# Chebyshev matrices fetched slot by slot instead of kept on chip

## The edit

Only a ring of two groups of rows is on chip in the first stage: row block 0 of all three matrices is loaded at the start into one half, and row block 1, then 2 to 7, into the other half, one per turn of the loop, each after the maxima of the block before are taken. Vs has a buffer of its own. In the second stage SyncE loads, in slot j, the column tile of slot j+1 (all three matrices, 128 x 3 x 8 x 128 float32) into one of two buffers, once the masks of slot j-1 have been taken, and `mask` reads it from there.

```diff
-            cheb = msb("cheb", [P, K, NT, N])
...
+                vstage = sb("v_stage", [P, NT, N])
+                cring = sb("cheb_rows", [P, 2, K, N])
...
-                        pool.dma_start(cheb[:, 1], a["vst"].rearrange("(t p) n -> p t n", p=P)).then_inc(s["vs"], 16)
-                        for k in (0, 2):
-                            pool.dma_start(cheb[:, k], a["cheb"][:, k]).then_inc(s["cheb"], 16)
+                        pool.dma_start(vstage[:, :, :], a["vst"].rearrange("(t p) n -> p t n", p=P)).then_inc(s["vs"], 16)
+                        pool.dma_start(cring[:, 0], a["cheb"][:, :, 1, :]).then_inc(s["cheb"], 16)
+                        pool.dma_start(cring[:, 1], a["cheb"][:, :, 0, :]).then_inc(s["cheb1"], 16)
...
                         x_low(1, 1)
-                        pool.wait_ge(s["vl"], NT)
-                        pool.dma_start(cheb[:, 1], a["cheb"][:, 1]).then_inc(s["cheb1"], 16)
                         with pool.Fori(1, B // 2 - 1) as d:
                             x_low(2 * d, 0)
                             x_low(2 * d + 1, 1)
                             pool.wait_ge(s["wmax"], d)
                             pool.dma_start(wstage[:, :], a["wt"].rearrange("(t p) o -> t p o", p=P)[d + 1]).then_inc(s["w"], 16)
+                            pool.wait_ge(s["chmax"], K * d)
+                            pool.dma_start(cring[:, 0], a["cheb"].rearrange("p k t n -> t p k n")[d + 1]).then_inc(s["cheb"], 16)
...
                         def cheb_max(k, d):
-                            dve.wait_ge(s["cheb1"] if k == 1 else s["cheb"], 16 if k == 1 else 16 * (K - 1))
-                            nc.vector.tensor_reduce(chmax[:, k, bass.ts(d, 1)], cheb[:, k, bass.ts(d, 1), :].rearrange("p a n -> p (a n)"),
-                                                    AX.X, ALU.max, apply_absolute_value=True).then_inc(s["chmax"], 1)
+                            if isinstance(d, int) and d == 0:
+                                dve.wait_ge(s["cheb1"], 16)
+                                nc.vector.tensor_reduce(chmax[:, k, 0:1], cring[:, 1, k, :],
+                                                        AX.X, ALU.max, apply_absolute_value=True).then_inc(s["chmax"], 1)
+                            else:
+                                dve.wait_ge(s["cheb"], 16 * d)
+                                nc.vector.tensor_reduce(chmax[:, k, bass.ts(d, 1)], cring[:, 0, k, :],
+                                                        AX.X, ALU.max, apply_absolute_value=True).then_inc(s["chmax"], 1)
...
+                ch = sb("cheb_tile", [P, 2, K, NT, P])
...
+                        def load_cheb(j):
+                            sp.dma_start(ch[:, j % 2], a["cheb"][:, :, :, j % NT * P:j % NT * P + P]).then_inc(s_ch[j % 2], 16)
...
                             load_bs(1)
+                            load_cheb(0)
...
                             if j == NT - 2 and not (isinstance(b, int) and b == B - 1):
                                 wait(sp, s_prod, 16 * b + 16)
                                 load_lr(b + 1)
+                            if not (isinstance(b, int) and b == B - 1 and j == NT - 1):
+                                wait(sp, s_pk, 24 * b + 3 * j)
+                                load_cheb(j + 1)
...
                             wait(dve, s_tr, n + 1)
+                            wait(dve, s_ch[j % 2], 64 * b + 16 * (j // 2) + 16)
                             for k in range(K):
                                 wait(dve, s_pkl, 3 * n - 2 + k)
-                                nc.vector.scalar_tensor_tensor(pk[:, k], cheb[:, k, :, j * P:(j + 1) * P], fac[:, 2:3],
+                                nc.vector.scalar_tensor_tensor(pk[:, k], ch[:, j % 2, k], fac[:, 2:3],
                                                                p_c[:, :, :], ALU.mult, ALU.mult).then_inc(s_pk, 1)
```

More of the change, by code:

```diff
@@ L335, in vs_max @@
                                     dve.wait_ge(s["vs"], 16)
-                                nc.vector.tensor_reduce(vmax[:, t:t + 1], cheb[:, 1, t, :], AX.X, ALU.max,
+                                nc.vector.tensor_reduce(vmax[:, t:t + 1], vstage[:, t, :], AX.X, ALU.max,
                                                         apply_absolute_value=True).then_inc(s["vmax"], 1)
@@ L349, in v_low @@
                             dve.wait_ge(s["vh"], t + 1)
-                            nc.vector.scalar_tensor_tensor(vt[:, 1, t, :], cheb[:, 1, t, :], fac[:, 4:5], vt[:, 0, t, :],
+                            nc.vector.scalar_tensor_tensor(vt[:, 1, t, :], vstage[:, t, :], fac[:, 4:5], vt[:, 0, t, :],
                                                            ALU.mult, ALU.subtract).then_inc(s["vl"], 1)
@@ L582, in step @@
                                 for t in range(NT):
-                                    nc.scalar.activation(vt[:, 0, t, :], cheb[:, 1, t, :], ACT.Copy, scale=fac[:, 4:5]).then_inc(s["vh"], 1)
+                                    nc.scalar.activation(vt[:, 0, t, :], vstage[:, t, :], ACT.Copy, scale=fac[:, 4:5]).then_inc(s["vh"], 1)
                         act.wait_ge(s["pA"], 10)
@@ L753, in metaformer_program @@
                 s_bs = [sem(f"s2_bs{i}") for i in range(2)]
+                s_ch = [sem(f"s2_ch{i}") for i in range(2)]
                 s_xres = [sem(f"s2_xres{i}") for i in range(2)]
```

## What the kernel has to compute

```python
# x: (16, 1024, 12, 16) float32; xp is the normalised x
x_tat = einsum('bnft,btu->bnfu', xp, E)              # temporal attention E, per batch
lhs_s = einsum('bnft,t->bnf', x_tat, W1) @ W2
rhs_s = einsum('f,bnft->btn', W3, x_tat)
prod_s = einsum('bnt,btm->bnm', lhs_s, rhs_s)
S = einsum('nm,bmv->bnv', Vs, sigmoid(prod_s + bs))
S = softmax(S, axis=1)
rhs_c = einsum('kij,bij,bift->kbjft', cheb, S, x_tat)  # cheb is masked by S, batch by batch
out = relu(einsum('kbjft,kfo->bjot', rhs_c, Theta))
x = x + out
# third stage: layer norm over tokens, x @ W_base + b_base + mixture of low-rank experts
```

## The kernel as it stood

| what | value |
|---|---|
| time, median of 3 runs | 3234.38 us (3233.83 to 3242.53) |
| span of the profiled execution | 3231.0 us |
| TensorE matmuls busy | 3017.4 us (93%) |
| VectorE busy | 2024.3 us (63%) |
| ScalarE busy | 1329.4 us (41%) |
| GpSimd busy | 607.2 us (19%) |
| 0 to 100 us: TensorE busy, DMA share | 53.80 us, 0.61 |
| 160 to 400 us (first stage): TensorE busy, DMA share, granted clock | 222.25 us, 0.42, 0.95 |
| 1000 to 1500 us (second stage): TensorE busy, DMA share, granted clock | 491.51 us, 0.20, 1.00 |
| 600 to 2400 us: TensorE idle ahead of p_a, put down to issue | 26.2 us in 12 times |

### One profiled run, no edit

The page is one execution under the profiler, slowest core; times in us unless marked ns, Lnnn a source line. Parts: engine busy times, 40 slices in busy tenths (PEclk is TensorE's granted clock), DMA queues, the critical chain, the costliest instruction groups (busy, mean ns, idle before and its releaser), DMA issues. The chain is left out here.

```text
span 3231.0 us, 58526 instructions
## 1 busy us (share of the span) xinstructions
PE 3017.4 (93%) x22672; PEld 2020.4 (63%) x22672; DVE 2024.3 (63%) x2661; ACT 1329.4 (41%) x1666; POOL 607.2 (19%) x444
## 2 busy tenths in 40 slices
PE   5899969999999999999999999999999999399899
PEld 4566646666666666666666666666666666255555
DVE  3777756665666666666666666666666666565653
ACT  3566644444444444444444444444444444211111
POOL 2232311111111111111111111111111111024233
PEclk9899989999999999999999999999999999699999
DMA  6444341212121221212121221212122120312111
GB/s 229 176 144 153 142 146 43 72 45 68 47 69 46 67 65 49 76 42 73 42 72 40 75 70 47 69 46 70 45 71 72 43 72 26 98 54 65 58 58 40
DMA packets 154115, 241.07 MB, mean 75 GB/s; under 512 B 16857, under 2 KB 98905, under 8 KB 153522
## 3 DMA queue, kind: packets, MB, share of 16 engines
q1 hardware_dynamic: 151202, 216.65, 20.7%
q0 software_dynamic: 2704, 21.18, 1.7%
HBM read 171.71 MB, written 66.06 MB: 74 GB/s over the span
## 5 line engine op out<-in xcount | busy, mean ns | idle before, releaser
L979 PE MATMUL p_b<-vt_split,sig 128*128 128x512 f16 x6144 | 1350.8, 380 | 4.4 <-POOL sig L817 4.4
L979 PEld LDWEIGHTS p_b<-vt_split,sig 128*128 128x128 f16 x6144 | 602.0, 98 | 703.8 <-issue 4.9
L1006 PEld LDWEIGHTS p_d<-y_split,p_split 128*128 128x128 f16 x9216 | 766.4, 98 | 34.3 <-issue 4.0
L1006 PE MATMUL p_d<-y_split,p_split 128*128 128x192 f16 x9216 | 783.8, 246 | 3.8 <-DVE p_split L862 3.8
L862 DVE TENSOR_TENSOR p_split<-p_k,p_split 128x1024 f16<-128x1024 f32 x384 | 596.0, 1577 | 72.3 <-ACT p_split L915 72.3
L852 DVE SCALAR_TENSOR_TENSOR p_k<-cheb,fac,p_c 128x1024 f32<-128x1024 f32 x384 | 478.6, 1274 | 8.0 <-PE p_c L989 8.0
L922 ACT ACTIVATE e_t<-p_b,nmx,fac 128x1024 f32<-128x1024 f32 x128 | 154.2, 1205 | 691.4 <-DVE nmx L871 691.4
L842 DVE SCALAR_TENSOR_TENSOR z<-p_a,fac,bs_tile 128x512 f32<-128x512 f32 x256 | 180.4, 746 | 404.1 <-PE p_a L967 398.6
L915 ACT ACTIVATE p_split<-p_k 128x1024 f16<-128x1024 f32 x384 | 389.8, 1046 | 23.9 <-DVE p_k L852 7.2
L817 POOL TENSOR_TENSOR sig<-z,sig 128x1024 f16<-128x1024 f32 x128 | 272.9, 2132 | 670.6 <-ACT sig L909 670.6
L823 POOL TENSOR_TENSOR x_tile<-conv,x_res 128x192 f32<-128x192 f32 x128 | 75.8, 593 | 1296.3 <-ACT conv L930 1296.3
(11 more groups left out here) (163 smaller groups left out, 1982.3 us busy)
## 6 DMA issues: line engine op xcount, KB each, us to landing
bs_tile<-in_bs SPq DMA_DIRECT2D x128, 512.0 KB, 3.6
y_scratch<-yt SPq DMA_DIRECT2D x128, 288.0 KB, 2.1
y_split<-y_scratch SPq DMA_DIRECT2D x128, 288.0 KB, 4.7
xf<-in_x SPq DMA_DIRECT2D x16, 768.0 KB, 5.0
cheb<-in_cheb POOLq DMA_DIRECT2D x3, 4096.0 KB, 24.4
x_res<-in_x SPq DMA_DIRECT2D x128, 96.0 KB, 2.0
x_scratch<-x_tile SPq DMA_DIRECT2D x128, 96.0 KB, 1.6
x<-x_scratch SPq DMA_DIRECT2D x64, 192.0 KB, 3.2
```

The lines of the kernel that those rows point to most:

```text
L979: last = nc.tensor.matmul(p_b[:, 512 * c:512 * c + 512], sig[:, j % 2, w, t], vt[:, m, t, 512 * c:512 * c + 512], start=(t == 0 and w == 0 ...
L1006: last = nc.tensor.matmul(p_d[:, j % 2, 0:C], pkx[:, w, k, t], yx[:, t, m, k * C:(k + 1) * C], start=(t == 0 and k == 0 and w == 0 and m = ...
```

## A guess before measuring

It took the first stage as bound by each batch's chain through all engines, VectorE included, and the second by TensorE. Sum: 3234 + 30 (late rows) + 5 (instruction fetches) - 3 (lighter start) = 3266 us, range 3238 to 3315.

## On the chip

Run time went up by 0.78%.

The changed kernel takes 3259.94 us (median of 4 runs, 3253.12 to 3267.1) against 3234.46 us before. The ratio is 1.0078 with a 95% interval of 1.0062 to 1.0094, which is 25 us slower. The profiled execution of the changed kernel spans 3251.4 us, that of the kernel before 3231.0 us, so the two traces show 20.4 us of the loss. Single traces scatter by some us even in a stage that is the same, so the loss is taken from the medians and the traces are read for its place.

A forecast was written before the change was run, and what follows sets the result against it.

The forecast's parts named there:

- The main cause: First stage: the new 1.5 MB load, issued behind the w_stage load, lands near 296 us, 6 us late for VectorE.
- The delay of each batch: First stage: the step grows by 5 us in six of the sixteen batches, +30 us.
- a wait of 6 us: First stage: VectorE wants the rows at 289.87 us, but they land near 296 us, 6 us late.
- slack of 1 us: First stage: about 1 us of the delay is slack, since kx waited for ScalarE.
- 2 us of latency: First stage, landing of the rows: 2 us added to about 6 us for 1.5 MB, scaled from Vs.
- The lighter start: Start of the first stage: 8 MB less to load may give back 3 us.
- The second stage: Tiles land in about 10 us, some 30 us before use: no wait expected, and 5 us from instruction fetches.
- slower instruction fetches at the loop's turn: Second stage: slower instruction fetches at the turn of the loop cost 5 us in all.
- the price of a piece: Second stage: 54 ns a piece on each of 16 engines, about 10 us for a tile of 3,072 pieces.
- The ways to the other side: First stage, not slower: rows arrive in time or later waits absorb the delay, 3231 us; faster 0.05, within 0.3% 0.16.
- Pieces did not cost 90 ns: Second stage, far side: 512 B pieces costing over 90 ns would make it wait for DMA in every slot.

## Afterwards

### Why the prediction was right in its result, and which of its terms were off

The forecast was 3266 us with a range of 3238 to 3315 us, slower as the likeliest case; measured were 3259.94 us.

**The main cause** was foreseen: rows of the Chebyshev matrices that were on chip long before they were read are now fetched one block ahead, land late in six batches of the first stage, and VectorE, which is on the path of the batch, stands still until they are there. The trace has 25.6 us of such waits. With the first maximum of a block taken later in the batch and every transfer kept, the waits were gone and the kernel took 3228.64 us, 3 us less than the kernel before beside it (3231.98 us). With the rows moved ahead of the block of W_base in the same queue the waits were halved to 12.9 us and it took 3241.44 us. The changed kernel itself stands 25.5 us above the kernel before (3259.94 against 3234.46 us).

**The delay of each batch** was put at 5 us in six batches, +30 us: a wait of 6 us less a slack of 1 us. The batches are timed in the traces from GpSimd's first instruction in one batch to that in the next. The six late batches took 172.3 us together and the same six of the kernel before 145.8 us, so each grew by 4.4 us, 26.5 us in all. From the start of the fourth batch to that of the last, the changed kernel took 313.9 us (124.98 to 438.89 us) and the kernel before 288.6 us (131.43 to 419.99 us), which is 25.4 us more. Three parts of the term were off:

- The wait was 3.4 to 5.1 us (4.3 us on average) and not 6 us. The rows were wanted some 4 us after their issue, about as forecast, but were there 7.5 to 9.3 us after it and not 10 us. The sum had added 2 us of latency to a time scaled from a whole landing, 14.9 us for 4 MB, which has its own latency in it.
- The slack of 1 us was read from one batch. In the kernel before, kx waited for ScalarE in three of the six batches (0.81, 1.13 and 1.21 us) and in the other three not at all.
- TensorE's clock was not in the sum. In four of the six batches the 36 matmuls behind the wait ran longer than 4.90 us, together by 8.9 us. The kernel before has slow batches of its own, and three of the same six took 6.0 us more there than the 23.3 us of the undisturbed ones. So the clock's part in the difference is small, some 3 us. It was read from the traces and not isolated.

So +30 was near +25.4 partly by luck: a wait taken too long and a slack taken off where there was mostly none.

**The lighter start** was put at a gain of 3 us, for 8 MB less; it is 5 MB less in the first loads and 4 MB less later, since the load of matrix 1 at 90.01 us is gone too. At the fourth batch the changed kernel was 6.4 us ahead. Some 5 us of it were made in the batch before. Its first instruction of GpSimd and that of the next batch, kernel before (with a wait of ScalarE in between), then changed kernel:

```profile
103.07 0.19 POOL L235 TENSOR_TENSOR turn<-rs,nmr 96x2 f32<-96x2 f32 x1 [12.32 <-ACT xt L514]
...
106.18 0.65 ACT L508 ACTIVATE yt<-p_y 128x576 f16<-128x576 f32 x1 [3.21 <-DMA y_scratch<-yt]
...
131.43 0.19 POOL L235 TENSOR_TENSOR turn<-rs,nmr 96x2 f32<-96x2 f32 x1 [15.65 <-ACT xt L514]
```

```profile
101.70 0.19 POOL L236 TENSOR_TENSOR turn<-rs,nmr 96x2 f32<-96x2 f32 x1 [25.14 <-ACT xt L520]
...
124.98 0.19 POOL L236 TENSOR_TENSOR turn<-rs,nmr 96x2 f32<-96x2 f32 x1 [13.22 <-ACT xt L520]
```

That batch took 28.4 us in the kernel before and 32.3 us in the other kernel that kept the large loads, and 23.3 us in all four kernels without them. In the kernel before, the 4 MB load of matrix 1 was then in flight beside the stores of y, and ScalarE waited 3.21 us in one go for such a store. The gain was not tried by itself. It is why the profiled loss is 20 us where the batches behind it lost 25 us. It would also fit the 3 us by which the kernel with the waits removed is ahead of the kernel before; but in that kernel's trace the lead of 6.3 us at the fourth batch is gone at the last (419.92 against 419.99 us), with six slow batches in between.

**The second stage** was put at no wait for the tiles, which held, and at +5 us for slower instruction fetches at the loop's turn, which was not there: TensorE's stalls at the turns were 28.5 us before and 29.7 us after (that they are fetches of instructions, no run shows). With the second stage alone changed the kernel took 3233.42 us (ratio 1.0006, 0.9991 to 1.0022), and without its fetches, the first stage alone changed, 3255.87 us (1.0079; there two column tiles were used in all slots). The 1.5 MB per slot was to land in 10 us and to bring the DMA share to four fifths. It landed in 7.8 us, and the share was 0.50. The step that failed is the price of a piece, 54 ns on one of 16 engines, from the loads of x with pieces of 768 B. By the same sum over the measured tile, (7.8 - 2.0) us x 16 / (3072 - 128) pieces, it is 32 ns. In bytes the two prices are close, 14 GB/s an engine for 768 B in 54 ns and 16 GB/s for 512 B in 32 ns, so here the time went by the bytes rather than by the count of pieces. The 4 MB load of Vs, in rows of 4 KB, comes to 20 GB/s an engine with the same 2.0 us taken off its 14.9 us. The Trainium skill (DMA: Bandwidth & Descriptors, "Specifications") states 512 B as the smallest transfer at line rate; the trace agrees roughly, with 16 GB/s for pieces of 512 B against 20 GB/s in the large load.

**The ways to the other side** did not come about. The rows did not land before they were wanted, and the delay was not taken up later in the batch: the late batches grew by 4.4 us each with waits of 4.3 us. Pieces did not cost 90 ns.

Not settled is the scatter: the changed kernel's four runs lie 14 us apart, and on the chip of the experiments the kernel before scattered by 18 us. Single traces do so too. The kernel with the second stage alone changed has the first stage of the kernel before, and its second stage began at 470.75 us against 461.35 us. So that the traces' 20.4 and 25.4 us come near the 25.5 us of the medians is in part chance. The clock in single batches, below, differs from trace to trace, but which runs it slowed was not traced.

### What to carry to other kernels

A load that replaces data kept on chip cost here by when it landed against its first reader, not by its bytes: 1.5 MB in each of 128 slots was free with a lead of some 30 us, while six loads of the same size with a lead of 4 to 5 us cost 25 us. Before moving a buffer, measure the lead against the landing time with all that is queued ahead of it; where it falls short, moving the first reader or the load is worth a try: here the reader moved by half a batch gave all of the time back, and the load moved by one place in its queue about two thirds. Where several engines take turns, as in this first stage, look for spare time in every batch and not in one: a late operand of a 1.2 us maximum made each batch longer by about as much as it was late.

### What the runs showed of the hardware

A wait ahead of TensorE can cost more than its length, when the clock falls with it. The changed kernel from 128 to 155 us, around the first late load (columns: busy time and count of PE, PEld, DVE, ACT, POOL, then granted clock, DMA share, GB/s):

```profile
128.00:140.00 12.00, 10.80 (x89) 8.14 (x88) 9.39 (x21) 8.01 (x16) 6.88 (x5) 1.00 0.46 171
140.00:145.00 5.00, 2.11 (x10) 0.78 (x8) 0.07 (x1) 3.19 (x5) 0.00 (x0) 0.92 0.99 342
145.00:155.00 10.00, 7.45 (x34) 4.80 (x35) 6.52 (x22) 2.13 (x3) 0.00 (x0) 0.53 0.32 112
```

TensorE stood idle for 5.44 us, and then worked on at a granted clock of 0.53, about its lower level of 1.2 GHz, so that 36 matmuls took 7.94 instead of 4.90 us: 3 us on top of the wait. In four of the six late batches these matmuls took longer than 4.90 us (6.25 to 7.94 us). The length of the gap alone did not decide it. Behind a gap of 2.41 us in the changed kernel they took 4.90 us, and behind one of 2.47 us in the kernel with the rows ahead of the block of W_base 7.48 us:

```profile
356.86 4.90 PE L614 MATMUL p_y<-kx,xt 96*128 96x288 f16 x36 [2.41 <-DVE kx L383]
```

```profile
146.65 7.48 PE L614 MATMUL p_y<-kx,xt 96*128 96x288 f16 x36 [2.47 <-DVE kx L383]
```

The Trainium skill (TensorE: Matmul & The Clock Gate, "What's actually happening") gives 1.2 GHz as the clock of the idle, cold state; the trace agrees, with 0.53 after the gap. The lines further down have the same level with TensorE busy, so it is not seen after idle time alone.

The clock also falls in batches with no such wait. The kernel before, from 274 to 294 us:

```profile
274.00:286.00 12.00, 10.63 (x94) 8.01 (x93) 8.50 (x17) 7.57 (x13) 7.33 (x6) 1.00 0.33 129
286.00:290.00 4.00, 4.00 (x31) 3.94 (x32) 3.81 (x11) 1.72 (x4) 0.00 (x0) 0.72 0.39 131
290.00:294.00 4.00, 4.00 (x12) 1.39 (x11) 2.42 (x2) 3.71 (x6) 0.00 (x0) 0.50 0.71 208
```

The granted clock fell from 1.00 by 0.72 to 0.50 while the profile shows TensorE busy for all of the 8 us, so here the lower level came without an idle stretch; in the 12 us before, the idle times add up to 1.4 us. That batch took 25.8 us, where others took 23.3 us. What set it off stays open. In the kernel with the maximum taken later, six of its batches from the fourth on took 25.8 us or so, and VectorE waited for rows in none of them. Both levels are thus part of this stage's time with and without late rows.
